# Two attentions run as one stream of 16 passes, with the first one's closing and the second one's projections placed in pieces between its steps

## What was changed

All 16 passes are one stream in one block. Passes 0 to 7 are causal, 8 to 15 not; the units of pass 8 run beside the last 14 steps of the first attention. Closing and projections work on groups of four token tiles (two groups per batch). Each group is ten pieces, put at steps counted from (pass 3, step 7) and (4, 3) for batch 0 and from (7, 7) and (8, 3) for batch 1. A piece that needs PSUM takes one of the same three ring banks. The ring's entries are counted in Python, with one semaphore per bank. The second projections have their own `parts` buffer, stored in passes 5 and 9. The clearing of `slots` moves from the end to (10, 8).

```diff
+            for g in range(PASSES):
+                for h in range(len(attention_steps(is_causal(g)))):
+                    attended["step"](g, h)
+                    for piece in pieces.get((g, h), ()):
+                        piece()
+            attended["last"]()
...
-            closed = close_attention(nc, inner, block, m, "a1", m["x"], m["x1"], True, sem)
-            w = load_attention_2(nc, inner, block, m, t, closed, sem)
-            projected = project(nc, inner, block, m, w, "a2", sem)
-            attended = attention(nc, inner, block, m, "a2", False, projected, sem)
...
+def between_schedule(work):
+    for b in range(B):
+        last = GROUPS * (b + 1) - 1
+        for c, start in enumerate(((last, 7), (last + 1, 3))):
+            g = NCH * b + c
+            for after, name, n in ((0, "turn_attention", g), (1, "multiply", g), (3, "norm_outer", g),
+                                   (5, "norm_inner", g), (6, "turn_hat", g), (7, "qk", 2 * g), (8, "v", g),
+                                   (8, "qk_rest", 2 * g), (9, "qk", 2 * g + 1), (10, "qk_rest", 2 * g + 1)):
+                put(start, after, name, n)
...
+    def multiply(g):
+        e = product[g] = ring["take"]()
...
+        def _(pe):
+            pe.wait_ge(*ring["read"](turned[g]))
...
+            ring["wait_free"](pe, e)
+            for i in range(G):
+                mm = nc.tensor.matmul(ring["bank"](e)[:, P * i:P * i + P], aT[:, g % 2, P * i:P * i + P], wo[:],
+                                      start=True, stop=True)
+            mm.then_inc(ring["ready"], 1)
...
+        def _(dve):
+            dve.wait_ge(ring["ready"], e + 1)
+            nc.vector.tensor_tensor(total[:, tiles, :], ring["bank"](e).rearrange("p (k d) -> p k d", k=G),
+                                    m["x"][:, tiles, :], ALU.add).then_inc(*ring["release"](e))
+            dve.wait_ge(*ring["read"](e))
+            statistics(dve, "outer", total, g)
+        scale("outer", g)
...
+    def qk(n):
+        g, which = divmod(n, 2)
+        c = g % NCH
+        e = made[n] = ring["take"]()
...
+            nc.tensor.matmul(ring["bank"](e), weights[which], m["xT"][:, CH * g:CH * g + CH], start=True,
+                             stop=True).then_inc(ring["ready"], 1)
...
+            act.wait_ge(ring["ready"], e + 1)
+            nc.scalar.activation(parts[:, which, 0, CH * c:CH * c + CH], ring["bank"](e), ACT.Copy).then_inc(part1, 1)
...
+        def _(dve):
+            dve.wait_ge(part1, n + 1)
...
+            nc.vector.tensor_tensor(rest[:, n % 2, :], ring["bank"](e), parts[:, which, 0, CH * c:CH * c + CH],
+                                    ALU.subtract).then_inc(*ring["release"](e))
...
+    def wait_free(pe, e):
+        if e >= RING:
+            pe.wait_ge(ring_read[e % RING], e // RING)
...
+    def step(g, h):
+        s = base[g] + h
+        def ahead(k):
+            n = PER * (s + LEAD) + k
+            if n < len(all_units):
+                unit(n)
+        ahead(0)
+        scores(s, 0)
+        ahead(1)
+        scores(s, 1)
+        ahead(2)
+        if s > 0:
+            values(s - 1)
+        ahead(3)
+        if h == TURN_1 and g > 0:
+            turn_outputs(g - 1, NCH - 1)
+        if h == turn_0(g):
+            turn_outputs(g, 0)
+        if s + LEAD in turn_m_at:
+            turn_maxima(*turn_m_at[s + LEAD])
```

More of the change, by code:

```diff
@@ L32 @@
 NIT = B * GROUPS
+PASSES = 2 * NIT
 GW = HG * DH
@@ L43 @@
 SLOTS = 3
-AHEAD = 6
+LEAD = 14
+PER = 4
 RING = 3
@@ L132, in build @@
+            attended = attention(nc, inner, block, m, projected, sem)
+            between = close_and_project(nc, inner, block, m, t, attended["ring"], projected, sem)
             attended["prime"]()
[L133 to L136, removed]
-            closed = close_attention(nc, inner, block, m, "a1", m["x"], m["x1"], True, sem)
-            w = load_attention_2(nc, inner, block, m, t, closed, sem)
-            projected = project(nc, inner, block, m, w, "a2", sem)
-            attended = attention(nc, inner, block, m, "a2", False, projected, sem)
[L142 to L151, removed]
@@ new lines, in build @@
+            projected["emit"](range(projected["items"]))
+            attended["opening"](between["store"], between["stored"])
+            between["load"]()
+            pieces = between_schedule(between)
+            pieces[10, 8] = [lambda: clear_slots(nc, inner, block, m, sem)]
+            for g in range(PASSES):
[3 more added lines that the diff above has]
+                        piece()
@@ new lines, in between_schedule, with put @@
+def between_schedule(work):
+    pieces = {}
+    order = [(g, h) for g in range(PASSES) for h in range(len(attention_steps(is_causal(g))))]
+    def put(start, after, name, n):
+        at = order[order.index(start) + after]
+        pieces.setdefault(at, []).append(lambda: work[name](n))
+    for b in range(B):
[6 more added lines that the diff above has]
+                put(start, after, name, n)
+    return pieces
@@ L367, in emit @@
             plan.append(("item", n))
[L368 to L373, removed]
+            if n > 0:
+                plan.append(("rest", n - 1))
+        plan.append(("rest", ns[-1]))
         @block.tensor
@@ L479, in store @@
             sp.dma_start(to, parts[:, which, p, b * T:b * T + T]).then_inc(stored, 16)
-    return dict(emit=emit, items=len(items), store=store, stored=stored, v_copied=v_copied, rest1=rest1)
-def attention(nc, ctx, block, m, name, causal, projected, sem):
-    def sb(n, shape, dt=F32):
[L492 to L503, removed]
-    TURN_1 = 2
[L505 to L520, removed]
-        out += [(what, 0) for what, at in (("turn_1", TURN_1), ("turn_0", TURN_0)) if h == at]
-        return out + [("turn_m", c) for c in range(NCH) if h == TURN_M[c][0]]
-    order = [(h, *e) for h in range(NS) for e in entries(h)]
-    number = {e: n for n, e in enumerate(order)}
-    NR = len(order)
-    opening = []
-    for v in range(LEAD):
-        opening += [(v // NS, per * (v % NS) + k, None) for k in range(per)]
-        opening += [((v - TURN_M_AT[c]) // NS, None, c) for c in range(NCH)
-                    if v >= TURN_M_AT[c] and (v - TURN_M_AT[c]) % NS == 0]
-    FIRST = len(opening) - 1
@@ new lines, in project, with is_causal, attention, turn_0 @@
+    return dict(emit=emit, items=len(items), store=store, stored=stored, v_copied=v_copied, rest1=rest1, part3=part3,
+                rest=rest)
+def is_causal(g):
+    return g < NIT
+def attention(nc, ctx, block, m, projected, sem):
+    def sb(n, shape, dt=F32):
+        return ctx.enter_context(nc.sbuf_tensor(f"a_{n}", shape, dt))
+    steps = [attention_steps(is_causal(g)) for g in range(PASSES)]
+    units = [max_units(is_causal(g)) for g in range(PASSES)]
+    assert all(PER * len(steps[g]) == len(units[g]) for g in range(PASSES))
+    base = [sum(len(steps[k]) for k in range(g)) for g in range(PASSES + 1)]
+    assert all(2 * n % PROBS == 0 for n in base)
+    chunk_end = [[max(i for i, step in enumerate(steps[g]) if step[0] == qc) for qc in range(NCH)]
+                 for g in range(PASSES)]
+    all_units = [(g, u) for g in range(PASSES) for u in range(len(units[g]))]
+    turn_m_at = {base[g] + chunk_end[g][c] + 2: (g, c) for g in range(PASSES) for c in range(NCH)}
+    TURN_1 = 2
+    def turn_0(g):
+        return chunk_end[g][0] + 3
@@ L536, in attention @@
     st = [m["st"][:, 2 * CH * s:2 * CH * (s + 1)].rearrange("p (j q) -> p j q", j=2) for s in range(2)]
-    ring = [m["mx"][:, CH * s:CH * (s + 1)] for s in range(RING)]
+    banks = [m["mx"][:, CH * s:CH * (s + 1)] for s in range(RING)]
     po = m["po"]
@@ L550, in s @@
     def s(n):
-        return sem(f"{name}_{n}")
+        return sem(f"a_{n}")
     stacks_in = [s(f"stacks_in{i}") for i in range(SLOTS)]
     mrows_in = [s(f"mrows_in{c}") for c in range(NCH)]
-    st_ready = s("st_ready")
-    exp_done = s("exp_done")
-    pv_done = s("pv_done")
+    st_ready, exp_done, pv_done = s("st_ready"), s("exp_done"), s("pv_done")
     ring_ready = s("ring_ready")
-    ring_read = s("ring_read")
+    ring_read = [s(f"ring_read{i}") for i in range(RING)]
     o_out = s("o_out")
@@ L564, in attention, with take, bank, release @@
     STACK_IN, M_IN = 16 * 2 * PARTS, 16 * PARTS
-    def run(engine, body):
-        for it in range(NIT):
-            body(it, it % SLOTS, lambda ahead: (it + ahead) // SLOTS + 1)
-    def run_steps(engine, step):
-        def body(it, slot, loads):
-            for h in range(CARRY, NS):
-                step(it, slot, h, loads)
-            if has(it, 1):
-                for h in range(CARRY):
-                    step(it + 1, (slot + 1) % SLOTS, h, lambda ahead: loads(ahead + 1))
-        for h in range(CARRY):
-            step(0, 0, h, lambda ahead: ahead // SLOTS + 1)
-        run(engine, body)
-    def is_int(it, n):
-        return isinstance(it, int) and it == n
-    def has(it, ahead):
```

(263 more changed lines are left out.)

464 lines of the change are left out of this document (236 added, 228 removed).

## The computation

```python
# B=2, T=1024, D=128, 16 heads of 8
q = x @ wq + x @ Aq @ Bq * 4;  k = x @ wk;  v = x @ wv + x @ Av @ Bv * 4
q, k = rope(q), rope(k)
a1 = softmax(causal(q k^T / sqrt(8))) v @ wo
x1 = layernorm(x + a1)                                  # outer norm
h  = layernorm(x1) * ln1_w + ln1_b                      # inner norm
q, k, v = split(h @ w_qkv)
a2 = softmax(q k^T / sqrt(8)) v @ w_proj                # no mask
x2 = x1 + a2
y  = x2 + top1_expert(layernorm(x2) * ln2_w + ln2_b)    # 8 experts, gelu, 512 hidden
out = layernorm(x1 + y)
```

## Where the time went without the edit

| what | value |
|---|---|
| median of the runs | 867.64 us |
| profiled execution, its time and its span | 867.7 us, 865.9 us |
| TensorE, VectorE, ScalarE, GpSimd busy | 748.1, 649.2, 471.1, 190.6 us |
| first attention's last exponential group, then its last output copy | 319.46 us, 320.67 us |
| first instruction of the closing's block (w_qkv load, power memset) | 322.88 us |
| first unit of the second attention's opening | 374.41 us |
| granted TensorE clock, 330 to 340, 340 to 374.4, 374.4 to 405, 412 to 720 us | 0.64, 0.75, 0.50, 1.00 |

### One profiled run, no edit

One profiled execution on the slowest core, in us unless ns is written; L12 is line 12 of the kernel. 1 busy time (PEld: TensorE's weight loads), 2 busy tenths in 40 slices (PEclk: granted clock), 3 DMA queues, 4 the chain that ended last, 5 costly groups with the idle time before them and its releaser, 6 DMA issues. The chain is left out here.

```text
span 865.9 us, 27305 instructions
## 1 busy us (share of the span) xinstructions
PE 748.1 (86%) x11870; PEld 379.0 (44%) x11871; DVE 649.2 (75%) x1364; ACT 471.1 (54%) x588; POOL 190.6 (22%) x338
## 2 busy tenths in 40 slices
PE   4829999999999985579999999999999999850895
PEld 2412555555555433312444444444444443450884
DVE  4939888888888507469999999999999993160464
ACT  1310556666665772400777777777777779610442
POOL 7210211121121104400111111111111111056486
PEclk9955999999999997855999999999999999965898
DMA  4251210210220000540101010101001003352221
GB/s 113 73 141 44 59 31 33 59 48 21 53 59 4 4 9 3 128 128 2 39 20 35 26 34 25 34 27 34 26 23 37 2 4 92 85 161 97 81 82 30
DMA packets 29492, 43.34 MB, mean 50 GB/s; under 512 B 6775, under 2 KB 22280, under 8 KB 28224
## 3 DMA queue, kind: packets, MB, share of 16 engines
q1 hardware_dynamic: 27168, 37.21, 15.9%
q0 software_dynamic: 1600, 3.36, 1.1%
q10 hardware_dynamic: 608, 1.07, 0.5%
HBM read 28.74 MB, written 12.93 MB: 48 GB/s over the span
## 5 line engine op out<-in xcount | busy, mean ns | idle before, releaser
L885 DVE TENSOR_REDUCE a_maxima<-mx 128x1 f32<-128x512 f32 (+3 forms) x896 | 512.8, 627 | 67.2 <-PE mx L738 37.7
L868 ACT ACTIVATE a_probs<-st 128x1024 f32<-128x1024 f32 x448 | 394.9, 933 | 246.8 <-PE st L750 153.0
L735 PE MATMUL mx<-ks,qs 96*32 96x512 bf16 (+3 forms) x3584 | 330.0, 385 | 31.9 <-issue 17.1
L750 PE MATMUL st<-qs,ks 128*32 128x512 bf16 (+3 forms) x3584 | 259.9, 359 | 3.2 <-ACT a_probs L868 2.7
L768 PE MATMUL po<-a_probs,vst 128*32 128x512 f32 (+3 forms) x1792 | 212.0, 547 | 0.7 <-ACT a_probs L868 0.6
L735 PEld LDWEIGHTS mx<-ks,qs 96*32 96x32 bf16 x3584 | 100.2, 97 | 209.8 <-DVE a_maxima L885 97.8
L750 PEld LDWEIGHTS st<-qs,ks 128*32 128x32 bf16 x3584 | 96.0, 97 | 80.1 <-ACT a_probs L868 22.2
L692 POOL TENSOR_TENSOR a_mparts<-a_mrows,a_zeros 16x128 bf16<-16x128 f32 x32 | 14.3, 447 | 523.5 <-DVEq L901 523.5
L768 PEld LDWEIGHTS po<-a_probs,vst 128*32 128x32 f32 x1792 | 53.7, 111 | 38.0 <-ACT a_probs L868 2.1
L738 PE MATMUL mx<-mask_qk,identb 128*32 128x128 bf16 x1024 | 60.8, 235 | 0.0
L753 PE MATMUL st<-mask_kq,identb 128*32 128x128 bf16 x1024 | 52.9, 220 | 0.0
(11 more groups left out here) (159 smaller groups left out, 536.1 us busy)
## 6 DMA issues: line engine op xcount, KB each, us to landing
qs<-parts_q SPq DMA_DIRECT2D x48, 192.0 KB
ks<-parts_k SPq DMA_DIRECT2D x48, 192.0 KB
w<-in_L_ffn_w SPq DMA_DIRECT2D x8, 512.0 KB, 8.1
parts_q<-a_probs SPq DMA_DIRECT2D x12, 256.0 KB, 4.5
parts_k<-a_probs SPq DMA_DIRECT2D x12, 256.0 KB, 4.7
slots<-no_token SPq DMA_DIRECT2D x1, 2955.5 KB, 14.0
moe_taken<-slots SPq DMA_DIRECT2D x23, 128.5 KB, 2.1
qs<-a_mparts SPq DMA_DIRECT2D x96, 4.0 KB, 1.7
```

The lines of the kernel that those rows point to most:

```text
L735: mm = nc.tensor.matmul(ring[bank][c:c + VW, 0:w], qs[0:MROW, slot, qb // QPC, j, q:q + VW], ks[0:MROW, slot, j, ck * CH:ck * CH + w], sta ...
L750: mm = nc.tensor.matmul(st[pair][c:c + VW, jj, 0:w], ks[:, slot, j, kb * P + c:kb * P + c + VW], qs[:, slot, qc, j, q0:CH], start=True, st ...
L868: nc.scalar.activation(probs[:, (2 * h + pair) % PROBS, :, 0:w], st[pair][:, :, 0:w], ACT.Exp).then_inc(exp_done, 1)
L885: nc.vector.tensor_reduce(maxima[:, slot, qb // QPC, QPC * j + qb % QPC, ck:ck + 1], ring[bank][:, 0:w], X, ALU.max).then_inc(ring_read, 1)
```

## Forecast, written ahead of the run

TensorE and VectorE were taken as both nearly full in the steady steps. From 867.6 us, less 79 for the seam, plus 20 of moved work and 12 of stalls, it predicted about 821 us, range 806 to 840.

## Timing with the edit

Change in run time: -3.7%.

The changed kernel took 835.89 us (median of 4 runs, 833.64 to 837.36) against 867.75 us before: a ratio of 0.9625, 95% interval 0.9607 to 0.9643. That is 32 us less; 47 us less were forecast. The profiled execution took 836.05 us, its span 834.2 us.

The account below looks back on a forecast made before the run.

Parts of the forecast that it names:

- The seam: Between the two attentions: about 114 us, with 14 steps without units, become 35 us beside the second attention's units, gaining 79 us.
- The pace of a step: Steady second attention: 64 exponentials, so 32 steps, in 80 us, 2.5 us a step; causal steps the same, 2.49 us.
- The pieces: Closing and projection work moved into the steps: 20 us of work charged plus 12 us of stalls for 40 pieces.
- the charge to VectorE alone: Closing and projection work among the steps: VectorE's about 27 us charged in full, less some 7 us of room.
- The room: Causal passes: VectorE has some 7 us free to take up part of the moved work.
- The start of the stream: First steps of the first attention: the prediction had no term for any loss there.
- The strongest way to the other side: Three in-order banks: each of 40 pieces stalls both engines 1.7 us, costing 68 us, time about 877 us; slower 0.03.

## Review

### Why the direction and the sum of the seam were right, and two terms were short

The kernel became 32 us faster because 114.5 us between the two attentions turned into 36.6 us, while the closing and projection work that stood there came back as 38 us among the steps, and a new wait near the start took 8 us. The forecast was 821 us, range 806 to 840; measured were 835.9 us, near the upper end.

**The seam, forecast at 79 us of gain: right.** The argument was that from about 296 us, when the first attention ran out of units for its maxima, to the second attention's first exponential near 410 us, 114 us pass, and that 14 steps with units would take 35 us instead. In the trace of the kernel before, the same two points lie at 295.31 and 409.82 us, 114.5 us apart. With all the closing and projection work left out of the stream, the same 14 steps took 36.6 us. That is 77.9 us of gain.

What of the gain comes from where: with the second attention's opening done alone again, and all else as changed, the kernel took 857.6 us, so the overlap of that opening with the last 14 steps is worth 21.7 us, two thirds of the net 32 us. The other part is the closing and the projections. Before, 53.7 us lay between the first attention's last output copy (320.67 us) and the first unit of the second opening (374.41 us), a wait of 10.2 us for the stacks among them; in the stream this work costs 37.9 us. With the twenty pieces of a batch back to back at one step the kernel took 844.7 us, so spreading them between the steps is worth 8.8 us.

**The pace of a step, read as 2.5 us: too low for the second attention.** The forecast halved 64 ScalarE instructions in 80 us. Four of them were output copies, as the count of exponentials alone in those 80 us of the kernel before shows:

```profile
L868 ACT ACTIVATE a_probs<-st x60: 1018/1021/1025, 469.5 to 549.7; 128x1024 f32<-128x1024 f32 x60
```

Twenty steps of the second attention in that kernel, from 496.53 to 551.70 us, take 55.2 us, 2.76 us each. It did little harm, since the 14 steps of the seam still have causal scores: 36.6 us instead of 35.

**The pieces, forecast at 20 us of work and 12 us of stalls: short by 5 to 6 us.** The forty pieces are the closing and projection work, placed between the steps. Without them the kernel took 798.7 us, so they cost 37.2 us: about 19 us in the steps with batch 0's, the rest with batch 1's. The failed step is the charge to VectorE alone, its 27 us less 7 us of room, with stalls at a flat 0.3 us a piece. With the 18.7 us of norms taken off VectorE the time fell by 13.0 us, and with TensorE 12.2 us less busy, by cutting its transposes and products in the pieces to a quarter, it fell by 7.1 us. Both engines' work is paid for, neither in full. The room was read about right: without pieces VectorE was busy for 51.5 of the 60.0 us of the 24 steps that carry batch 0's, 8.5 us of room. That the three banks between the engines keep one's work from hiding behind the other's is argued from their waits, as no run changed the number of banks. In the 40 us from 360 us TensorE was busy for 34.6 and VectorE for 35.8.

**The start of the stream, forecast at nothing: 7.9 us.** This step was missing, and it is the larger part of the 15 us by which the forecast was short. The forecast looked at the seam only, and the change also moved the load of the second projection's weights and their scaling to a place behind the first attention's opening. The load was issued at 93.09 us behind the row maxima's transfers, VectorE stood for 7.13 us before the scaling, and by the fifth step the exponentials were 7.9 us late. With these two instructions moved ahead of the opening that step came 7.4 us earlier and the kernel took 829.5 us, 6.4 us less by the medians. The wait was not visible in the profile before, but it was in the diff: a wait for a load in VectorE's order ahead of the first steps' reductions.

On the page "Perfetto Trace Analysis" (section Tensor Engine Instruction (MATMUL, LD_WEIGHTS)) the Trainium skill says that VectorE, ScalarE and GpSimd are strictly first in, first out. By that rule, the trace agrees: the 0.23 us scaling, whose result TensorE first reads at 230.4 us, held back every reduction behind it for 7.13 us.

The sum by what was measured: 867.7 - 77.9 (seam) + 37.9 (pieces) + 8.1 (start, from the first to the fifth step in the kernel without pieces, which has the early wait too) gives 835.8 us. All three terms come from the same three traces, so that the sum closes is no test of them. The forecast's was 867.6 - 79 + 32 + 0. Of the 15 us between them 8 are the start, 6 the pieces and 1 the seam.

**The strongest way to the other side** was 1.7 us of stall for each of forty pieces on top of their work. Work and stalls together came to 37.2 us, 0.9 us a piece.

### What to carry to other kernels

Where two equal pipelined stages follow each other, price the seam as one span: from the last step that still prepares a later one to the first step of the next stage. Here that reading was right to 2 us (79 against 77.9). Then charge the moved work to both nearly full engines, not only to the fuller one: here a cut on either brought back more than half of itself. And for every instruction that the change puts on an in-order engine, look up when its load is issued in its own queue: one scaling of 0.23 us cost 6 to 8 us.

### What the runs showed of the hardware

A pause of TensorE costs more than itself. Behind a pause in which TensorE waited 5.01 us, the exponentials came 7.4 us later than in the kernel without the pause. From 96 to 100 us the granted clock was 0.50 (1.2 GHz) in the changed kernel and 1.00 in the other, and in that time the lateness of VectorE's reductions grew from 5.3 to 7.4 us, with VectorE waiting for TensorE. A shorter wait was also followed by the lower clock: TensorE waited 1.55 us up to 220.09 us, at 1.00, and ran at 0.50 from 221.42 to 224.83 us.

A TensorE at the lower clock can look fully busy. With the second opening done alone, straight behind steps at 1.00, the granted clock was 0.50 from 362 to 384 us, and TensorE is shown busy for 21.64 of 22.05 us. Before the clock fell, it was busy for 0.40 us of every 0.60, waiting each time for a reduction:

```profile
352.59 0.40 PE L870 MATMUL mx<-ks,qs 96*32 96x512 bf16 x4 [0.20 <-DVE a_maxima L883]
353.19 0.40 PE L870 MATMUL mx<-ks,qs 96*32 96x512 bf16 x4 [0.20 <-DVE a_maxima L883]
```

VectorE was busy for 21.87 of the 22.05 us and sets the pace there, so the lower clock cost little. The kernel before shows the same: 0.50 in the opening of its second attention, with TensorE shown busy for 34.93 of 35.41 us. The Trainium skill (page "TensorE: Matmul & The Clock Gate", section What's actually happening) says that a gate sets the clock by how busy TensorE has been recently. By that rule, the trace agrees for the pause at 91 us; in the opening the busy time in the profile does not tell it, as it is longer at the lower clock for the same work: in the changed kernel four matmuls of a unit took 0.40 us at 220.09 us, at 1.00, and 0.68 us at 223.91 us, at 0.50.
